# Exchanged partitions for the 64-token halves of the second sequence, so that both sequences' 64x64 products use different corners of the array, with a new order of work

### Which function is being tuned?

```python
q = _l2norm(q) * SCALE
k = _l2norm(k)
g_eff = -jnp.exp(A_log)[:, None] * jax.nn.softplus(g_grouped + dt_bias.reshape(H, NG))
beta = jax.nn.sigmoid(hidden_states @ Wb)
def step(S, inp):
    qt, kt, vt, gt, bt = inp
    S = S * jnp.exp(gt)[..., None]
    err = jnp.einsum('bhk,bhkv->bhv', kt, S)
    delta = bt[..., None] * (vt - err)
    S = S + kt[..., None] * delta[:, :, None, :]
    ot = jnp.einsum('bhk,bhkv->bhv', qt, S)
    return (S, ot)
...
y = o * jax.nn.silu(gate)
y = y * jax.lax.rsqrt(jnp.mean(y * y, -1, keepdims=True) + EPS) * norm_w
return y.reshape(B, T, H * DV) @ Wo
```

### What was edited?

Until now partition half 0 held the first 64 tokens of a 128-token block and half 1 the last 64, in both sequences. Now the second sequence has its halves exchanged. `solve` takes both sequences in one slot, one with rows and columns 0 to 63 of the array and the other with 64 to 127; `explain` of 64-token blocks and `products` of level 6 also put the sequences into different corners or columns. `products` of level 7 and `explain` of 128-token blocks are split into two 64-column matmuls for each sequence. `outputs` has four matmuls instead of six, two of them twice as wide. On ScalarE the copies `rows`, `level_5`, `widen`, `level_6` and `silu_v` are cut into more instructions (of one unit: `rows` 4 to 8, `widen` 4 to 8, `level_5` 4 to 6, `level_6` 2 to 3, `silu_v` 1 to 2); on VectorE `take` works on 128 partitions. The lists of all five engines get a new order; TensorE's is shown whole. On ScalarE `gate` moves up behind the first `rows`, and `tap_q` ahead of `silu_k`; on VectorE `fir_k`, `fir_q` and the `scale` steps move up; on GpSimd the `scale` steps of unit a come ahead of `query_norm`. Three waits are added, one of `out_scale` and two of `norms`. In the prologue the product with `Wb` is split by the new order of tokens.

```diff
@@ -198,10 +198,10 @@
             KQ = hb("KQ", [P, LEVELS, 2, TU])
             A = hb("A", [P, SMALL, NU, 32])
             Aq = hb("Aq", [P, NU, 32])
-            AqT = hb("AqT", [P, NU, P])
+            AqT = hb("AqT", [P, 3 * BU, P])
             A5 = hb("A5", [P, NU, 32])
-            A6 = hb("A6", [64, NU, 64])
-            A7, Aq7 = hb("A7", [P, BU, P]), hb("Aq7", [P, BU, P])
+            A6 = hb("A6", [P, BU, 64])
+            A7 = hb("A7", [P, BU, P])
...
-            LO, UP = slice(0, 64), slice(64, P)
+            def lane(p):
+
+                return slice(64 * p, 64 * p + 64)
+
+            def first_token(slot, q):
+
+                blk, h = slot // 2, slot % 2
+                return ((q // 2) ^ h) * T + blk * P + 64 * h + 32 * (q % 2)
+
+            def aq(blk, b_):
+
+                return 3 * b_ + 2 * blk
...
@@ -564,7 +571,11 @@
                         act.wait_ge(s_fv, nth(s_fv, a, 3))
                         if not (a[0] is None and a[1] == 0):
                             act.wait_ge(s_vt, nth(s_vt, a, 1, 1))
-                        act.activation(V[:, :], Vr[:, :], ACT.Silu).then_inc(s_V, 1)
+                        to = V.rearrange("p (k x s) -> p k x s", k=2, x=4)
+                        for b_, x in enumerate((slice(0, 4, 3), slice(1, 3))):
+                            of = Vr[:, b_ * T:(b_ + 1) * T].rearrange("p (k h s) -> p k h s", k=2, h=2)
+                            last = act.activation(to[:, :, x, :], of, ACT.Silu)
+                        last.then_inc(s_V, 1)
 
                     def square_k(a):
                         act.wait_ge(s_K, nth(s_K, a, 1))
@@ -583,10 +594,10 @@
 
                     def rows(c, k):
 
-                        blk, r = ((0, LO), (0, UP), (1, LO), (1, UP))[k]
                         act.wait_ge(s_solve, nth(s_solve, c, k + 1))
-                        act.copy(seqs(dl, blk, r), bC[r, 0:BU * P].rearrange("p (b n) -> p b n", b=BU))\
-                           .then_inc(s_dl, 1)
+                        for p in range(2):
+                            last = act.copy(dl[lane(p), 2 * (k // 2) + (p ^ k % 2), :], bC[lane(p), 0:P])
+                        last.then_inc(s_dl, 1)
 
                     pm = bM1[:, 0:NU * 32].rearrange("p (n j) -> p n j", n=NU)
 
...
@@ -614,10 +626,12 @@
                         if not (b[0] is None and b[1] == 0):
                             act.wait_ge(s_o, nth(s_o, b, 1, 1))
                         pa = bOdd[:, 0:NU * 64].rearrange("p (n k i) -> p n k i", n=NU, k=2)
-                        for q in range(2):
-                            r = slice(64 * q, 64 * q + 32)
+                        for p in range(2):
+                            r = slice(64 * p, 64 * p + 32)
                             act.copy(A5[r, :, :], pa[r, :, 0, :])
-                            last = act.copy(AqT[r, :, 64 * q + 32:64 * q + 64], pa[r, :, 1, :])
+                            for h in range(2):
+                                last = act.copy(AqT[r, aq(0, p ^ h):aq(1, p ^ h) + 1:2, 64 * h + 32:64 * h + 64],
+                                                pa[r, h::2, 1, :])
                         last.then_inc(s_l5, 1)
 
                     def half_step_5(b):
@@ -653,7 +667,9 @@
                             act.wait_ge(s_o, nth(s_o, b, 1, 1))
                         for q in range(4):
                             r = slice(32 * q, 32 * q + 32)
-                            last = act.copy(AqT[r, :, r], Aq[r, :, :])
+                            for h in range(2):
+                                b_, i0 = (q // 2) ^ h, 64 * h + 32 * (q % 2)
+                                last = act.copy(AqT[r, aq(0, b_):aq(1, b_) + 1:2, i0:i0 + 32], Aq[r, h::2, :])
                         last.then_inc(s_wide, 1)
 
                     def level_6(b):
@@ -661,9 +677,11 @@
                         act.wait_ge(s_prod, nth(s_prod, b, 7))
                         if not (b[0] is None and b[1] == 0):
                             act.wait_ge(s_o, nth(s_o, b, 1, 1))
-                        px64 = bEven[0:64, :].rearrange("p (n k i) -> p n k i", n=NU, k=2)
+                        px64 = bEven[:, 0:BU * P].rearrange("p (n k i) -> p n k i", n=BU, k=2)
                         act.copy(A6[:, :, :], px64[:, :, 0, :])
-                        act.copy(AqT[0:64, :, 64:128], px64[:, :, 1, :]).then_inc(s_l6, 1)
+                        for b_ in range(BU):
+                            last = act.copy(AqT[lane(b_), aq(0, b_):aq(1, b_) + 1:2, 64:P], px64[lane(b_), :, 1, :])
+                        last.then_inc(s_l6, 1)
 
                     def level_7(b):
 
@@ -672,7 +690,7 @@
                             act.wait_ge(s_o, nth(s_o, b, 1, 1))
                         px = bOdd.rearrange("p (b k i) -> p k b i", k=2, b=BU)
                         act.copy(A7[:, :, :], px[:, 0, :, :])
-                        act.copy(Aq7[:, :, :], px[:, 1, :, :]).then_inc(s_l7, 1)
+                        act.copy(AqT[:, 1::3, :], px[:, 1, :, :]).then_inc(s_l7, 1)
 
                     def values(b):
 
...
@@ -908,10 +930,11 @@
 
                     def take(c, k):
 
-                        blk, r = ((0, UP), (1, slice(0, P)), (1, UP))[k]
                         dve.wait_ge(s_explain, nth(s_explain, c, k + 1))
-                        dve.tensor_tensor(seqs(R, blk, r), seqs(R, blk, r),
-                                          bC[r, BU * P:2 * BU * P].rearrange("p (b n) -> p b n", b=BU), ALU.subtract)\
+                        to = (slice(1, 2), slice(2, 4), slice(3, 4))[k]
+                        n = to.stop - to.start
+                        dve.tensor_tensor(R[:, to, :], R[:, to, :],
+                                          bC[:, P:(1 + n) * P].rearrange("p (n v) -> p n v", n=n), ALU.subtract)\
                            .then_inc(s_take, 1)
 
                     def gated_output(c):
...
@@ -1112,14 +1145,14 @@
                         pe.wait_ge(s_sqk, nth(s_sqk, a, 1))
                         if not (a[0] is None and a[1] == 0):
                             pe.wait_ge(s_inv5, nth(s_inv5, a, 1, 1))
-                        columns(bM2[:, 256:256 + NU], sqk).then_inc(s_ssk, 1)
+                        columns(bM2[:, 256:256 + NU], sqk, first_token).then_inc(s_ssk, 1)
 
                     def own_keys(a):
...
@@ -1151,24 +1184,28 @@
 
                             for n in range(NU):
                                 for q in range(4):
-                                    t0 = n * P + 32 * q
+                                    t0 = first_token(n, q)
                                     m0 = t0 // (2 * s)
                                     last = pe.matmul(ps[32 * q:32 * q + 32, n * 32:(n + 1) * 32], kq[:, 0, t0:t0 + 32],
...
-                                                 mv_[:, :, n, 1, :], start=True, stop=True)
+                            for blk in range(2):
+                                for b_ in range(BU):
+                                    t0 = b_ * T + blk * P
+                                    last = pe.matmul(ps[lane(b_), blk * P:(blk + 1) * P], kq[:, 0, t0:t0 + 64],
+                                                     mv_[:, :, t0 // P, 1, :], start=True, stop=True)
                         else:
                             for b_ in range(BU):
-                                last = pe.matmul(ps[:, b_ * T:(b_ + 1) * T], kq[:, 0, b_ * T:b_ * T + P],
-                                                 kq[:, :, b_ * T + P:(b_ + 1) * T], start=True, stop=True)
+                                for h in range(2):
+                                    t0 = b_ * T + 64 * h
+                                    last = pe.matmul(ps[lane(b_ ^ h), b_ * T:(b_ + 1) * T], kq[:, 0, t0:t0 + 64],
+                                                     kq[:, :, b_ * T + P:(b_ + 1) * T], start=True, stop=True)
                         last.then_inc(s_prod, 1)
 
                     def mult_1(b, lv):
...
@@ -1219,9 +1255,9 @@
                             pe.wait_ge(s_R, nth(s_R, c, 1))
                             pe.wait_ge(s_ms, nth(s_ms, c, 2, 1))
                         passed()
-                        for b_ in range(BU):
-                            n = 2 * b_ + blk
-                            last = pe.matmul(bC[r, b_ * P:(b_ + 1) * P], XC[r, n, :], R[r, n, :], start=True, stop=True)
+                        for p in range(2):
+                            r = lane(p)
+                            last = pe.matmul(bC[r, 0:P], XC[r, k, :], R[r, k, :], start=True, stop=True)
                         last.then_inc(s_solve, 1)
 
                     def explain(c, k):
@@ -1232,33 +1268,33 @@
                         pe.wait_ge(big, nth(big, c, 1))
                         passed()
                         for b_ in range(BU):
-                            to = slice((BU + b_) * P, (BU + b_ + 1) * P)
                             if k == 1:
-                                last = pe.matmul(bC[:, to], A7[:, b_, :], dl[:, 2 * b_, :], start=True, stop=True)
```

(133 more changed lines are left out.)

72 lines of the change are left out of this document (27 added, 45 removed).

### What did one profiled run look like?

The page is one execution under the profiler, slowest core; times in us unless marked ns, Lnnn a source line. Parts: engine busy times, 40 slices in busy tenths (PEclk is TensorE's granted clock), DMA queues, the critical chain, the costliest instruction groups (busy, mean ns, idle before and its releaser), DMA issues. The chain is left out here.

```text
span 1175.9 us, 59313 instructions
## 1 busy us (share of the span) xinstructions
PE 1055.4 (90%) x23080; PEld 689.3 (59%) x23080; DVE 882.5 (75%) x2128; ACT 544.1 (46%) x1442; POOL 305.8 (26%) x367
## 2 busy tenths in 40 slices
PE   6427799999999999999999999999999987799997
PEld 5214466666666666666666666666666664544445
DVE  4866678888887888887888887888887862657672
ACT  1214255555555555555555555555555542142320
POOL 1021133333333333333333333333333330000000
PEclk9758699999999999999999999999999987599999
DMA  4043323333333333333333333333333320045551
GB/s 125 0 164 98 135 85 108 107 94 103 103 94 94 99 106 101 107 105 100 106 105 94 103 103 94 94 101 105 103 105 99 111 62 5 14 136 187 187 189 37
DMA packets 98061, 119.66 MB, mean 102 GB/s; under 512 B 26448, under 2 KB 58576, under 8 KB 98032
## 3 DMA queue, kind: packets, MB, share of 16 engines
q1 hardware_dynamic: 98032, 119.26, 33.0%
HBM read 113.85 MB, written 5.37 MB: 101 GB/s over the span
## 5 line engine op out<-in xcount | busy, mean ns | idle before, releaser
L461 POOL TENSOR_TENSOR KQ<-dec,Q 128x256 f32<-128x256 f32 x256 | 204.1, 818 | 453.2 <-ACT Q L561 448.2
L1073 PE MATMUL pX<-hT,wh 128*128 (+1 forms) x512 | 270.2, 653 | 36.7 <-DVE Kr L827 13.9
L869 DVE TENSOR_TENSOR KQ<-dec,K 128x512 f32<-128x512 f32 x256 | 182.5, 723 | 0.2
L1073 PEld LDWEIGHTS pX<-hT,wh 128*128 128x128 f32 x512 | 91.2, 198 | 118.8 <-issue 106.5
L596 ACT COPY M<-pM 128x128 f32<-128x128 f32 x128 | 34.0, 265 | 183.6 <-PE pM L1186 182.1
L1224 PE MATMUL pM<-R,XC 64*64 64x128 f32 x512 | 83.7, 285 | 24.2 <-issue 23.0
L882 DVE COPY_PREDICATED A<-masks,pW 128x64 f32<-128x64 int32 x160 | 39.5, 247 | 80.8 <-PE pW L1156 76.2
L1186 PEld LDWEIGHTS pM<-X,A 32*32 32x32 f32 x5120 | 56.4, 108 | 54.7 <-issue 48.3
L588 ACT COPY dl<-pM 64x256 f32<-64x256 f32 x128 | 46.4, 362 | 87.7 <-PE pM L1224 87.7
L1186 PE MATMUL pM<-X,A 32*32 32x32 f32 x5120 | 74.5, 195 | 12.0 <-issue 5.7
L1156 PEld LDWEIGHTS pW<-KQ 128*32 128x32 f32 x5120 | 57.3, 112 | 46.8 <-issue 45.2
(11 more groups left out here) (212 smaller groups left out, 1988.8 us busy)
## 6 DMA issues: line engine op xcount, KB each, us to landing
dec<-decay_dram SPq DMA_DIRECT2D x256, 256.0 KB
wh<-Wh_dram SPq DMA_DIRECT2D x128, 128.0 KB, 3.6
cwb<-route_dram SPq DMA_DIRECT2D x32, 512.0 KB, 4.0
wo<-Wo_dram SPq DMA_DIRECT2D x32, 128.0 KB, 2.1
w<-w_dram SPq DMA_DIRECT2D x64, 64.0 KB, 2.0
decay_dram<-lev SPq DMA_DIRECT2D x8, 256.0 KB, 4.5
decay_dram<-lev SPq DMA_DIRECT2D x1, 2048.0 KB, 7.9
lev<-wmod_dram SPq DMA_DIRECT2D x1, 1536.0 KB, 6.5
```

Of the source, the lines that this page charges most:

```text
L461: pool.tensor_tensor(later(KQ[:, lv, 1, :], s), later(dec[:, lv, :], s), later(Q[:, :], s), ALU.mult).then_inc(s_qscaled, 1)
L869: dve.tensor_tensor(KQ[:, lv, 0, :], dec[:, lv, :], K[:, :], ALU.mult).then_inc(s_scaled, 1)
L1073: last = pe.matmul(ps, wh[:, w, c, :], hT[:, c, bass.ds(t0, TU)], start=c == 0, stop=c == DC - 1)
```

### What were the times without the change?

| what | value |
|---|---|
| time, median of 3 runs | 1174.78 us (1173.49 to 1175.5) |
| the profiled execution: its time, its span | 1177.75 us, 1175.9 us |
| mean granted TensorE clock in it | 0.94 of full |
| TensorE matmul busy | 1055.4 us, 90% of the span |
| VectorE busy | 882.5 us, 75% |
| ScalarE busy | 544.1 us, 46% |
| GpSimd busy | 305.8 us, 26% |

### What was expected?

TensorE was taken to bound the 32 loop passes of 27.0 us; 1.7 us saved per pass, with 0.5 us of new waits, left about 1.2 us, about 34 us in all: 1141 us, between 1117 and 1170.

### Did it help?

Run time went up by 13.9%.

The changed kernel takes 1338.57 us (median of 4 runs, 1332.89 to 1342.9) against 1174.37 us: a ratio of 1.139 with a 95% interval of 1.1356 to 1.1424. Its profiled execution took 1332.89 us with a span of 1331.1 us; the mean granted TensorE clock fell from 0.94 to 0.879.

A forecast was written before the change was run, and what follows sets the result against it.

The forecast's parts named there:

- 0.5 us of new waits: Attention loop, each pass: waits the change was expected to add, 0.5 us, leaving about 1.2 us per pass as gain.
- the whole sum: Attention loop: TensorE time removed, together 1.7 us per pass, all on TensorE's path, though not all reaching the end.
- The two corners: TensorE: streaming halved, 0.21 us off each of four solves and two explains, 0.43 off level 6; 1.7 us per pass.
- a tail of about 0.22 us: TensorE matmuls in one corner: each record about 0.11 us of streaming, behind a tail of about 0.22 us.
- 1.2 us of it would reach the end: Attention loop: about 1.2 us gained per pass over 31 full passes, 37 us; about 34 us with the filling passes.
- The other side named: Level 7 and wide explain lose the gains, ScalarE stalls TensorE 0.4 us per pass; about 1187 us; chance of slower 0.13.
- eleven more copies: ScalarE, chain of solves: the change gives it eleven more small copies.

### Why was the prediction wrong?

**Main cause: the new order of loads on SyncE.** The change was forecast at 1141 us and took 1338.57 us. With SyncE's old list put back and everything else of the change kept, the kernel took 1106.61 us, 5.6% under the 1171.8 us measured beside it for the kernel before; so the list costs 232 us. The new list by itself, put into the kernel before, made it 1684.17 us (one run). The new list loads the key weights near its end, behind the load of the value weights, which waits for the value projection, and behind seven decay tables. In the changed kernel SyncE passed that wait at 504.83 us, issued the key weights at about 514.0, and TensorE, out of other work at 515.34, began the key projection at 520.99. It waited 6.1 us in each pass (108.9 us in 18). Moving that one load to the front gave 1178.98 us, and moving the value weights behind four of the loads of the burst as well gave 1114.81 us. The loss comes back in every pass because it is a circle: the value projection comes after the key projection in TensorE's list, the value weights wait for it, the key weights stand 9.2 us behind them in SyncE's list, and the next key projection waits for the key weights, 7.0 us after their issue in the pass with the 5.65 us wait. How much of that last time is a transfer slowed by the burst ahead of it was not measured apart.

**The clock added to it.** After the wait the granted clock was 0.50 from 520.9 to 525 us and 0.64 from 525 to 528, and the projection took 3.78 us instead of 1.98. An estimate from these clocks: at full clock the work of the two stretches would have taken 4.1 x 0.50 + 3.0 x 0.36 = 3.1 us less. Wait and lower clock in the pass shown, 5.65 + 3.1 = 8.8 us, cover the 8.0 us by which a pass is longer than with the old list of loads: 18 passes in 600 us are 33.3 us each, and the old list gives 25.3. The Trainium skill's page "TensorE: Matmul & The Clock Gate", section "HAM oscillation — how this bites in real kernels", describes a loop whose wait for a transfer in every round lets each round start at the lower clock. This trace agrees: in the seven passes from 380 to 594 us the projection behind the wait (5.35 to 7.33 us) takes 3.47 to 3.78 us instead of 1.98.

**The step that failed.** The prediction counted "0.5 us of new waits" per pass and laid the whole sum on TensorE's path, with VectorE and ScalarE as the only engines that could add waits. It gave the new list of loads no term, though the change moves the key weights from the middle of SyncE's list to near its end, behind a load that waits for the value projection, and though the key projection is among the first steps of TensorE's pass. In place of the 0.5 us the runs showed 6.1 us of waiting for these weights in each pass, and some 3 us of lower clock behind it. The slack could be read from the kernel before: the key weights were issued at 497.85 us and used at 511.69, 13.8 us later, with the value weights only at 504.83. Behind the value weights and seven tables of nearly 1 us of issue each, that slack is gone: 504.83 + 7 x 0.9 is 511.1 us, without the other loads and the transfer.

**What was right.** The two corners were forecast to save 1.7 us of TensorE's time in a pass. Measured in the changed kernel, four solves went from 0.65 to 0.43 us, two explains from 0.65 to 0.44 and level 6 from 1.09 to 0.66: 0.88 + 0.42 + 0.43 = 1.7 us. The page "TensorEngine Tiling (Array Packing)" of the Trainium skill, section "Key Properties", says that different tiles can run their weight loads and matmuls in parallel. The trace agrees, though a solve takes two thirds of its old time and not half: 0.22 us were saved, and by the prediction's estimate a tail of about 0.22 us of each group does not shrink. That 1.2 us of it would reach the end was right too: with the exchange alone, under all the old lists, a pass fell from 27.0 to 25.8 us and the kernel took 1135.05 us, ratio 0.9672. What the other 0.5 us went into was not looked at.

**The other side named was not the one that came.** As the strongest way to a slower kernel the prediction said that the two records of one matmul would hold each other up in one corner and cost the products of level 7 and the `explain` of 128-token blocks what the rest gains, and that ScalarE's longer list would stall TensorE. In the changed kernel level 7 takes 1.08 us against 1.13 and this `explain` 0.66 against 0.71. The rows, the two of the kernel before first:

```profile
506.85 1.13 PE L1170 MATMUL pW<-KQ 128*128 128x256 f32 x4
...
519.26 0.71 PE L1237 MATMUL pM<-dl,A 128*128 128x128 f32 x4
...
506.26 1.08 PE L1207 MATMUL pW<-KQ 128*64 128x256 f32 x8
...
527.41 0.66 PE L1273 MATMUL pM<-dl,A 128*64 128x128 f32 x8
```

ScalarE's longer list did no harm either: with the exchange alone TensorE is busy 574.34 of 600 us. The prediction's eleven more copies leave out the second instruction of `silu_v`; ScalarE has twelve more instructions of one unit.

**What the new compute lists are worth.** No term was given for them. With the old loads they bring 28 us more (1135.05 to 1106.61). So without the new list of loads the change would have come out below the stated range of 1117 to 1170 us: the sum lacked two terms of opposite sign.

### What carries over to other kernels?

The queue of loads was a list like that of any engine here: a wait in it held back every load behind it, whatever those loads themselves waited for. The one wait for the value projection, with 9.2 us of issue behind it, left TensorE without key weights for 6.1 us in each pass. When the lists of the compute engines are reordered, measure for each load the time from its issue to its first use and from the event that it waits for to its place in the list, and put a load that waits for late work of a pass behind all that early work of the next needs. An order that looks good by counting each engine's work must be priced with the list of loads as one of the engines; here a good change of layout was hidden under it.

The page "DMA: Bandwidth & Descriptors" of the Trainium skill, section "Rules for kernel authors", advises to issue a transfer early and to wait for it late. The runs here agree: the key weights issued early alone gave 160 us back.

### What did the runs show of the hardware that was not expected?

The issue of loads is not free: four decay tables of 256 KB take SyncE 3.53 us, about 0.9 us each, so a burst of seven tables and a few weights held back the load behind it by 9 us. All the while the transfers kept only 0.46 of the DMA engines busy, as the row of the changed kernel for that stretch shows (busy us of PE, PEld, DVE, ACT, POOL, granted clock, DMA share, GB/s):

```profile
504.80:514.00 9.20, 8.42 (x247) 5.61 (x232) 6.23 (x20) 7.33 (x27) 2.11 (x3) 1.00 0.46 138
```

And one wait of 5.65 us cost more than its length, since TensorE came back at a granted clock of 0.50 and was still at 0.64 from 525 to 528 us.
